# Cross-attention and quantised FFN on one core: scratch rows, second-chunk buffers, load order and the FFN weights' preparation rearranged

### What is the reference?

```python
def xattn(x, ctx, pos):                  # x: (32, 64, 256), ctx: (32, 64, 128)
    q = rope((x @ Wq).reshape(b, n, 32, 8), pos)
    k, v = split(ctx @ Wkv)
    k = rope(k.reshape(b, n, 32, 8), pos)
    w = softmax(einsum('bqhd,bkhd->bhqk', q, k) / sqrt(8))
    return einsum('bhqk,bkhd->bqhd', w, v).reshape(b, n, 256) @ Wout + bout

def ffn(x):
    sw1, sw2 = max(abs(W1)) / 7, max(abs(W2)) / 7
    h = fq(x, s1, -8, 7) @ fq(W1, sw1, -8, 7).T + fq(b1, s1 * sw1, int32)
    return fq(relu(h), s2, 0, 15) @ fq(W2, sw2, -8, 7).T + fq(b2, s2 * sw2, int32)

x = x + xattn(layernorm(x), ctx, pos)
x = x + ffn(layernorm(x))                # fq(a, s, lo, hi) = clip(round(a / s), lo, hi) * s
```

### What does the change do?

- The scratch of q has half the rows and is written once; a wide round takes six store instructions where it took ten. The main load of q reads those rows twice, so a chunk's main load takes nine instructions where it took six.
- `k_st[1]` and `q_st[1]` get storage of their own. They are padded by GpSimd before the rounds, and chunk 1 is loaded during them.
- Inside the attention loop each load is issued when its buffer has been read out.
- `w1` and `w2` are both loaded after the last store. Their largest values, scaling and rounding are cut into halves and quarters, which VectorE and ScalarE do one at a time at the end of attention steps 4 to 16.
- The loops of ScalarE, VectorE and TensorE over the attention steps are unrolled, and a few instructions swap places.

```diff
-    w1f = trig_or_ffn[:, 0:4 * WIDE]
-    w2f = sb("w2f", [P, 4 * WIDE])
+    w1f, w2f = (trig_or_ffn[:, i * 4 * WIDE:(i + 1) * 4 * WIDE] for i in range(2))
...
-    k_st0 = sb("k_st0", [P, TRIPLES * CHUNK], f16)
-    q_st0 = sb("q_st0", [P, TRIPLES * CHUNK], f16)
-    k_st, q_st = ([b.rearrange("p (g t) -> p g t", g=TRIPLES) for b in pair] for pair in (
-        (k_st0[:, :], prod_or_out[:, 0:TRIPLES * CHUNK // 2].bitcast(f16)),
-        (q_st0[:, :], trig_or_ffn[:, 4 * WIDE:4 * WIDE + TRIPLES * CHUNK // 2].bitcast(f16))))
...
-    STORES = 16 * 10
-    MAX_LOADS, MAIN_LOADS, V_LOADS = 16 * 6, 16 * 6, 16 * 2
+    STORES = 16 * 6
+    MAX_LOADS, MAIN_LOADS, V_LOADS = 16 * 6, 16 * 9, 16 * 2
...
             zero_around(0)
-            sp.dma_start(w2f.rearrange("p (k n) -> p k n", k=FT),
-                         t["w2"].rearrange("(k p) n -> p k n", p=P)).then_inc(ld_w2, 16)
             zero_around(1)
...
                     for c in range(2):
-                        halves = qk_scr[w, 2 * n + c].rearrange("(i a e x) (h t) -> i a (x h) e t", i=2, a=2, e=2, h=HEADS)
-                        tok = slice(c * CHUNK, (c + 1) * CHUNK)
-                        both = hl[n][w].rearrange("p a e t -> p (a e) t")[:, :, tok]
-                        rows = qk_scr[w, 2 * n + c].rearrange("(i r x) (h t) -> i (x h) r t", i=2, x=HD // 2, h=HEADS)
-                        sp.dma_start(rows[0], both).then_inc(scr_ok[n], 16)
+                        halves = stage[n][w].rearrange("p (m t) -> p m t", m=4)[:, :, c * CHUNK:(c + 1) * CHUNK]
                         if w:
-                            for a in range(2):
-                                sp.dma_start(halves[1, 1 - a], hl[n][1][:, a, :, tok]).then_inc(scr_ok[n], 16)
+                            rows = scr[1][2 * n + c].rearrange("(m i x) (h t) -> i (x h) m t", i=2, x=HD // 2, h=HEADS)
+                            for i in range(2):
+                                sp.dma_start(rows[i], halves).then_inc(scr_ok[n], 16)
                         else:
-                            sp.dma_start(rows[1], both).then_inc(scr_ok[n], 16)
+                            sp.dma_start(scr[0][2 * n + c].rearrange("(m x) (h t) -> (x h) m t", x=HD // 2, h=HEADS),
+                                         halves).then_inc(scr_ok[n], 16)
...
-            def load_main(chunk, b):
+            def load_main_k(chunk, b):
...
+
+            def load_main_q(chunk, b):
+                for row, heads, cols in shares():
+                    for r in (row, row + 2 * HD):
+                        sp.dma_start(qk[r:r + 2 * HD, b, 0, heads, :].rearrange("r h t -> r (h t)"),
+                                     chunk_of(0, chunk)[:, cols]).then_inc(ld_main[b], 16)
...
             store_scratch(0)
             sp.wait_ge(ld_zero, ZEROED)
-            sp.wait_ge(pad_ok, 3)
+            sp.wait_ge(pad_ok, 6)
             sp.wait_ge(scr_ok[0], STORES)
             load_max_k(0, 0)
             load_max_q(0, 0)
-            load_main(0, 0)
+            load_main_k(0, 0)
+            load_main_q(0, 0)
             store_scratch(1)
-            sp.wait_ge(scr_ok[1], STORES)
             load_max_k(1, 1)
+            load_max_q(1, 1)
             store_scratch(2)
+            load_main_k(1, 1)
+            load_main_q(1, 1)
             sp.wait_ge(v_clear, 2)
             sp.wait_ge(v_ones, 2)
             sp.wait_ge(vhi_ok, NWIDE)
             sp.wait_ge(vlo_ok, NWIDE)
             load_v(0, 0)
             store_scratch(3)
-            sp.wait_ge(pad_ok, 6)
-            load_max_q(1, 1)
-            load_main(1, 1)
             sp.wait_ge(prod_half, 4 * NWIDE)
-            sp.dma_start(w1f.rearrange("p (k n) -> p k n", k=KD),
-                         t["w1"].rearrange("(k p) n -> p k n", p=P)).then_inc(ld_wf, 16)
-            sp.wait_ge(scr_ok[2], STORES)
-            sp.wait_ge(scr_ok[3], STORES)
+            for w, raw, k, ld in (("w1", w1f, KD, ld_wf), ("w2", w2f, FT, ld_w2)):
+                sp.dma_start(raw.rearrange("p (k n) -> p k n", k=k), t[w].rearrange("(k p) n -> p k n", p=P)
+                             ).then_inc(ld, 16)
...
-
                 first = isinstance(it, int) and it == 0
-                if not first:
+                if first:
+                    sp.wait_ge(m_sb, 2)
+                    sp.wait_ge(scr_ok[1], STORES)
+                else:
                     max_row(it, 0)
-                    load_max_q(it * 2 + 1, 1)
                     load_v(it * 4, 0)
+                    sp.wait_ge(st_ps, 4 * GROUPS * it)
+                    load_main_k(it * 2 + 1, 1)
                     max_row(it, 1)
-                    load_main(it * 2 + 1, 1)
                 if not last:
                     load_max_k(it * 2 + 2, 0)
+                    load_max_q(it * 2 + 2, 0)
+                if not first:
+                    load_main_q(it * 2 + 1, 1)
                 max_row(it, 2)
+                load_v(it * 4 + 2, 1)
                 if first:
                     sp.wait_ge(bout_ok, 3)
                     sp.wait_ge(rows_ok, 3)
                     for i in range(3):
                         sp.dma_start(bout_rows[i:i + 1, :], boutp[0:1, i, :]).then_inc(ld_rows, 16)
                 if not last:
-                    load_max_q(it * 2 + 2, 0)
-                load_v(it * 4 + 2, 1)
+                    sp.wait_ge(st_ps, 4 * GROUPS * it + 2 * GROUPS)
+                    load_main_k(it * 2 + 2, 0)
                 max_row(it, 3)
                 if not last:
-                    load_main(it * 2 + 2, 0)
                     load_max_k(it * 2 + 3, 1)
-
-            sp.wait_ge(m_sb, 2)
+                    load_max_q(it * 2 + 3, 1)
+                    load_main_q(it * 2 + 2, 0)
+
             loads(0, False)
...
+            pads(1)
...
-            pool.wait_ge(v_clear, 2)
-            pads(1)
...
-                if n == 1:
+
+            def weight_round(step):
+
+                i = step % 4
+                if step < 4:
                     act.wait_ge(isw_ok[1], 1)
-                    nc.scalar.activation(w2f[:, :], w2f[:, :], ACT.Identity, scale=ISW[:, 1:2], bias=rnd[:, 0:1]
-                                         ).then_inc(wr_ok, 1)
-
-            def weight_round():
-
-                act.wait_ge(wr_ok, 1)
...
             def exps(it, ph, gs):
 
@@ -637,21 +637,19 @@
                 l, m, o = (lagged(it, j, lag) for lag in (2, 1, 3))
                 if l:
                     exps(*l, (0,))
-                    high_probs(*l, (0,))
                 if m:
...
-                if isinstance(it, int) and it == 0 and j == 1:
-                    weight_round()
-
-            for j in range(4):
-                step(0, j)
-            with act.Fori(1, TAIL) as it:
+                if 2 <= it < TAIL:
+                    weight_round(4 * it + j - 8)
+
+            for it in range(TAIL):
                 for j in range(4):
                     step(it, j)
...
-            def weight_max(i):
+            def weight_max(i, half):
 
                 dve.wait_ge((ld_wf, ld_w2)[i], 16)
-                V.tensor_reduce(wmax[:, i:i + 1], (w1f, w2f[:, :])[i], AX.X, ALU.max,
-                                apply_absolute_value=True).then_inc(wm_ok[i], 1)
+                part = (w1f, w2f)[i][:, half * 2 * WIDE:(half + 1) * 2 * WIDE]
+                ins = V.tensor_reduce(wmax[:, i, half:half + 1], part, AX.X, ALU.max, apply_absolute_value=True)
+                if half:
...
+            def weight_round(second, half):
+
+                cols = slice(half * 2 * WIDE, (half + 1) * 2 * WIDE)
+                if second:
+                    dve.wait_ge(w1r_ok, half + 1)
+                    V.tensor_scalar(w1q.rearrange("p k n -> p (k n)")[:, cols], w1f[:, cols], ROUND, SMIN,
+                                    ALU.subtract, ALU.max).then_inc(w1u_ok, 1)
...
-            weight_max(1)
...
-                if n == 0:
-                    weight_scale(1)
...
+                if (it, j) in ((1, 2), (2, 0)):
+                    weight_scale(it - 1)
...
-                    if j == 1:
-                        weight_max(0)
-                    if j == 2:
-                        weight_scale(0)
-                        weight_round()
-                    if j == 3:
-                        weight_clip(0)
-                        weight_clip(1)
-                        biases()
+                if it == 0 and j == 0:
+                    dve.wait_ge(ld_bout, 16)
+                    dve.wait_ge(rot_half, 4 * NWIDE)
+                    three_parts(bout[:, :], boutp, bout_ok)
+                if 1 <= it < TAIL:
+                    weights(4 * it + j)
                 if isinstance(it, int) and it == TAIL:
                     after_tail_step(j)
+
+            def weights(step):
+
+                if step < 8:
+                    weight_max(step // 2 - 2, step % 2)
+                elif step == 8:
+                    biases()
+                elif step < 13:
```

(110 more changed lines are left out.)

### What did one profiled run look like?

One profiled execution on the slowest core, in us unless ns is written; L12 is line 12 of the kernel. 1 busy time (PEld: TensorE's weight loads), 2 busy tenths in 40 slices (PEclk: granted clock), 3 DMA queues, 4 the chain that ended last, 5 costly groups with the idle time before them and its releaser, 6 DMA issues.

```text
span 251.9 us, 5904 instructions
## 1 busy us (share of the span) xinstructions
PE 180.3 (72%) x2110; PEld 122.4 (49%) x2114; DVE 165.7 (66%) x342; ACT 152.2 (60%) x249; POOL 129.2 (51%) x118
## 2 busy tenths in 40 slices
PE   0696689984420304679697898969799758899994
PEld 0182255651210203557475676747576536366663
DVE  2681797879970008999567567848778786877442
ACT  5757067692260212758659577857779762978850
POOL 1494177969931030837738456865858885100000
PEclk9999779999555555759869679988979997999999
DMA  6999955899799980129374573968663000011213
GB/s 142 332 280 267 244 138 160 222 179 316 209 283 303 193 220 2 45 50 209 96 174 85 120 135 90 209 89 182 117 150 69 3 3 0 0 44 42 80 49 125
DMA packets 36058, 35.62 MB, mean 141 GB/s; under 512 B 6350, under 2 KB 32872, under 8 KB 35816
## 3 DMA queue, kind: packets, MB, share of 16 engines
q1 hardware_dynamic: 35620, 35.15, 57.0%
q10 hardware_dynamic: 420, 0.24, 0.4%
HBM read 18.73 MB, written 10.49 MB: 116 GB/s over the span
## 4 chain that ended last, share of the span: by engine, by line
POOL 22%; issue 17%; SPq 17%; PE 13%; DMA 13%; DVE 10%; ACT 5%; POOLq 1%; ACTq 0%; DVEq 0%
POOL proj_or_probs L488 21%; DMA w2f<-in_w 6%; PE ps L1235 5%; DMA trig_or_ffn<-in_w 4%; SPq L296 3%; ACT trig_or_ffn L671 3%; SPq L299 3%; DVE prod_or_out L811 2%; PE ps L1223 2%; PE ps L1127 2%; DMA qk_scr<-proj_or_probs 2%; SPq L301 2%; SPq L318 1%; DVE trig_or_ffn L937 1%; DMA qk_scr<-hl_or_h 1%
## 5 line engine op out<-in xcount | busy, mean ns | idle before, releaser
L488 POOL TENSOR_TENSOR proj_or_probs<-ctx_or_p,proj_or_probs 128x512 f16<-128x512 f32 x64 | 75.3, 1179 | 59.3 <-ACT proj_or_probs L614 58.1
L853 DVE TENSOR_REDUCE nmax<-ps 128x8 f32<-128x512 f32 x64 | 43.3, 687 | 18.9 <-PE ps L1091 17.7
L602 ACT ACTIVATE ctx_or_p<-ps 128x512 f32<-128x512 f32 x64 | 37.8, 591 | 28.9 <-PE ps L1106 27.6
L614 ACT ACTIVATE proj_or_probs<-ctx_or_p 128x512 f16<-128x512 f32 x64 | 40.3, 630 | 3.0
L1091 PE MATMUL ps<-qk,trig_or_ffn 96*64 96x192 f16 (+2 forms) x208 | 15.0, 266 | 25.6 <-DMA trig_or_ffn<-qk_scr 13.8
L446 POOL TENSOR_TENSOR rot_or_w<-prod_or_out 128x512 f32<-128x512 f32 x16 | 23.0, 1455 | 13.4 <-DVE prod_or_out L811 13.1
L1127 PE MATMUL ps<-xln_or_v,proj_or_probs 128*128 128x36 f16 x768 | 26.2, 185 | 1.0 <-POOL proj_or_probs L488 0.5
L1127 PEld LDWEIGHTS ps<-xln_or_v,proj_or_probs 128*128 128x128 f16 x768 | 23.0, 101 | 5.4 <-POOL proj_or_probs L488 2.0
L1091 PE MATMUL ps<-qk,q_st 96*64 96x192 f16 (+2 forms) x208 | 15.4, 273 | 14.3 <-DVE nmax L853 9.9
L1091 PEld LDWEIGHTS ps<-qk,trig_or_ffn 96*64 96x64 f16 x208 | 9.7, 130 | 27.2 <-DVE nmax L853 12.5
L811 DVE TENSOR_TENSOR prod_or_out<-ps,trig_or_ffn 128x512 f32<-128x512 f32 x32 | 19.9, 680 | 1.1 <-PE ps L1036 1.1
(11 more groups left out here) (138 smaller groups left out, 337.7 us busy)
## 6 DMA issues: line engine op xcount, KB each, us to landing
qk_scr<-proj_or_probs SPq DMA_DIRECT2D x14, 256.0 KB, 3.7
qk<-qk_scr SPq DMA_DIRECT2D x16, 176.0 KB, 3.6
qk_scr<-hl_or_h SPq DMA_DIRECT2D x10, 256.0 KB, 2.6
xln_or_v<-v_all SPq DMA_DIRECT2D x16, 144.0 KB, 3.0
out_y<-prod_or_out SPq DMA_DIRECT2D x8, 256.0 KB, 2.2
x_sb<-in_x SPq DMA_DIRECT2D x1, 1536.0 KB, 9.8
qk<-qk SPq DMA_DIRECT2D x1, 1536.0 KB, 19.0
qk_scr<-hl_or_h SPq DMA_DIRECT2D x12, 128.0 KB, 2.2
```

The source lines that it names most:

```text
L488: nc.gpsimd.tensor_tensor(p_lo[:, ph % 2, cols], p32[:, g, :], p_hi[:, ph % 2, cols], ALU.subtract).then_inc(plo_ok, 1)
L602: nc.scalar.activation(p32[:, g, :], ps[:, 2 + g % 2, :], ACT.Exp, scale=SM_SCALE).then_inc(exp_ok, 1)
L614: nc.scalar.activation(p_hi[:, ph % 2, 512 * g:512 * g + 512], p32[:, g, :], ACT.Copy).then_inc(phi_ok, 1)
L853: V.tensor_reduce(nmax[:, ph % 2, HG * g:HG * g + HG], ps[:, g % 2, :].rearrange("p (h k) -> p h k", k=SEQ), AX.X, ALU.max, negate=True).t ...
```

### How long did it take before?

| what | before |
| --- | --- |
| time, median of 3 runs | 254.27 us (254.25 to 254.64) |
| time of the profiled execution | 253.72 us |
| its span | 251.9 us |
| TensorE matmul busy | 180.3 us (72%) |
| VectorE busy | 165.7 us (66%) |
| ScalarE busy | 152.2 us (60%) |
| GpSimd busy | 129.2 us (51%) |
| DMA packets, bytes | 36058, 35.62 MB |

### What happened to the run time?

Faster: a run takes 7.7% less time than it did.

The changed kernel takes 235.65 us (233.41 to 238.83) where the kernel before takes 254.26 us: a ratio of 0.9227, interval 0.9154 to 0.9300. The ratios leave out executions over 1.5% longer than the kernel's fastest (here 237.21 and 238.83 us), while the medians count them all. The first came to step 4 later by 2.8 us and took 2.7 us more from there to step 15.

What follows compares the result with a forecast made beforehand. The prediction took VectorE's two waits for FFN weights to stand on the path: 254.3 - 22.7 - 5 - 4 + 4 + 2 = 228.6 us, less 3 for clock and loop control, gave 226 us, range 217 to 236.

Steps and rivals of the forecast that it cites:

- takes all 22.7 us out of this place: Attention step 1: VectorE's 20.4 us wait for w1 and its 2.29 us reduction were claimed to leave the path, 22.7 us off.
- The rounds, 5 us: Before the rounds: VectorE's 7.0 us wait for w2 and one more reduction go, 9.3 us together, with 5 us on the path.
- The backlog, 2 us: After the last store: w1 and w2 go ahead of chunk 2's loads on the same queue, which may come late, 2 us added.
- The loop, 3 us: Attention loop: 4 us off for earlier loads, 3 us off for clock and loop control, 4 us on for the weights' work.
- earlier loads: Inside the loop: earlier issue gives back about 4 us of TensorE's 7.1 us of waits for chunk loads.
- clock and loop control: TensorE's clock may come up sooner without idling before the loop, and three engines lose loop control: 3 us off together.
- the weights' work: Weights' work moves into the attention loop, where ScalarE and VectorE have little slack: 4 us added.

### Why was the prediction right in direction and range, and too large in size?

**Right.** Faster was forecast and came: 254.26 to 235.65 us. The predicted 226 us was 9.7 us too low. The measured time lies 0.35 us inside the slow end of the range of 217 to 236, with one term of the sum badly off, so that it lies inside is in part luck.

**The step that failed: "takes all 22.7 us out of this place".** The prediction counted VectorE's 20.4 us wait for w1 and the reduction behind it as time that goes away with the wait. Less the 2 us that it put on a backlog of transfers, this makes 20.7 us between attention steps 1 and 4; the two profiles show 15.7 us there. The wait did go, and another took its place: TensorE stood still for 9.9 us (11.4 us in a longer execution) before attention step 4, until a row of maxima of 8 KB and bias rows of 0.5 KB had landed behind 2 MB of weights and the next chunk's loads. With VectorE's reductions over w1 put back into step 1 in the changed kernel, it waited 13.4 us for w1, the stall of TensorE vanished, and the time was 234.28 us against 234.99 us without. With all the weights moved behind the next chunk's loads, the stall shrank to 3.2 us and one of 8.4 us came two steps later, at 236.66 us. In the kernel before, taking w1's wait alone away gave 7.6 us by the medians and 11.8 us by the shortest execution, not 22.7. VectorE's wait was where the kernel stood while SyncE's queue delivered; in this stretch that queue was the bound.

**The main cause.** The gain comes from transfers that are through sooner: in the profiles attention step 4 transposes its maxima at 87.88 us in place of 110.80. The largest part shown by an experiment is the scratch stores, six per 512 tokens in place of ten and 2 MB less in all. With q stored a second time, which gives back the bytes of before with eight stores per 512 tokens, the changed kernel took 242.27 us in place of 234.99: 7.3 of some 19 us. With that, the early w2, the late loads of chunk 1 and the wait for w1 all put back at once it took 244.25 us, so the other three add 2 us to the stores' 7.3, about as much as the runs can resolve. That leaves 9 to 10 us, half of the gain, which these edits don't bring back. The traces put 5.7 us of it before w1's arrival: the stores begin 2.2 us sooner, as the wait for w2 that was put back lasted 4.8 us and not the 7.0 of before, and a 3.5 us wait of SyncE for landed stores has gone. They put 3.9 us into the steps behind it, where the weights' further work has gone from VectorE. This half is read from the traces and wasn't tried singly, so its cause stays open.

**The rounds, 5 us.** The prediction put 5 us on rounds that no longer wait for w2. They did begin sooner, by 6.0 us at the first store (36.64 to 30.61 us), and the profiles show 7.2 us gained by attention step 1. But with w2's transfer and a wait of 4.8 us for it put back ahead of them, which brings back 3.9 of the 6.0 us and takes w2 out of the later queue, the kernel took 235.77 us, ratio 0.9218 against 0.9230: what the earlier start alone gives is not shown.

**The backlog, 2 us.** The prediction put 2 us on loads that come late behind w1 and w2. It named the mechanism and mis-sized it: the stall was 9.9 us. The Trainium skill, DMA: Bandwidth & Descriptors, section "Queues, rings and completion order", says that a transfer's semaphore increment lands only after every earlier write of the same DMA engine; the trace agrees with it, 6.6 to 7.0 us for 0.5 KB here and 1.7 us for the same rows in the kernel before, though a mere turn in the queue would look the same.

**The loop, 3 us.** The prediction took 4 us off for earlier loads and 3 us for clock and loop control, and put 4 us on for the weights' work. Nothing came in sum: attention steps 4 to 15 took 77.97 us in place of 77.95. TensorE's waits for chunk loads fell to 3.1 us from the 7.1 counted, but VectorE's busy time there rose from 54.8 to 68.0 us, and TensorE waited 2.9 us for the two weight maxima. The granted clock of these steps was 0.88 in place of 0.85. Which of these offset which wasn't tested. What follows step 15 took 1.2 us more, for which the prediction had no term.

### What carries over to other kernels?

When a wait for a transfer is found on the chain, look at what the queue does meanwhile. In this kernel the DMA engines were at 0.9 around it; moving the wait or the transfers only chose who stood still, and what paid was stores and their bytes taken out of the stretch. A price for such a wait should be bounded by the time at which the queue can have delivered what the next steps need. Giving small transfers a place ahead of large ones was no gain by itself: with the weights moved behind the bias rows, the next row of maxima was late in their place.

### What was not expected of the hardware?

Three transfers of 0.5 KB took 6.6 to 7.0 us from issue to landing behind larger ones, and a row of 8 KB up to 11.6 us with 2 MB just ahead of it. Four different arrangements of the same transfers, with waits of 9.9, 13.4, 13.0 + 5.1 + 2.9 and 5.7 + 3.8 us in different places, ended within 0.9 us of each other by their medians (234.09 to 234.99 us) and within 1% by their ratios (0.9144 to 0.9243).
